# One transformer stack on a Trainium2 core: expert loops with the empty turns first, attention's blocks taken out at another step, and the output product in three split passes

**Profiler page.** One profiled execution on the slowest core, in us unless ns is written; L12 is line 12 of the kernel. 1 busy time (PEld: TensorE's weight loads), 2 busy tenths in 40 slices (PEclk: granted clock), 3 DMA queues, 4 the chain that ended last, 5 costly groups with the idle time before them and its releaser, 6 DMA issues. The chain is left out here.

```text
span 3442.8 us, 62670 instructions
## 1 busy us (share of the span) xinstructions
PE 3169.4 (92%) x15900; PEld 2438.0 (71%) x15901; DVE 2074.3 (60%) x3567; ACT 1588.6 (46%) x2094; POOL 898.3 (26%) x772
## 2 busy tenths in 40 slices
PE   7889999998889999999999958887998999999996
PEld 6745545454467789999999943334787999999995
DVE  4266656563376456666666648997664666666663
ACT  2224444444221155655555646633123555655553
POOL 0010000000011233333433323432113333333332
PEclk9979999999999999999999979998999999999998
DMA  5421111111220167776776540014115777777654
GB/s 179 121 56 39 38 39 38 39 38 36 92 81 13 65 176 173 168 170 162 178 177 168 127 130 13 28 58 168 37 42 143 182 178 184 169 170 175 161 136 108
DMA packets 139561, 383.46 MB, mean 111 GB/s; under 512 B 21488, under 2 KB 22256, under 8 KB 135408
## 3 DMA queue, kind: packets, MB, share of 16 engines
q1 hardware_dynamic: 86832, 254.23, 23.8%
q0 software_dynamic: 52608, 127.69, 19.6%
HBM read 281.42 MB, written 104.63 MB: 112 GB/s over the span
## 5 line engine op out<-in xcount | busy, mean ns | idle before, releaser
L1691 DVE TENSOR_TENSOR first_lo<-first_raw,first_hi x232 | 562.6, 2425 | 95.2 <-ACT first_hi L1634 94.7
L1588 POOL DMA_INDIRECT acc_rows<-g_y,first_ids_out x232 | 375.0, 1616 | 931.7 <-ACT g_y L1645 664.7
L568 DVE TENSOR_REDUCE b_part_max<-b_p_ring 128x1 f32<-128x512 f32 (+3 forms) x640 | 360.1, 605 | 263.6 <-PE b_p_ring L655 161.8
L1634 ACT ACTIVATE first_hi<-first_raw x232 | 469.4, 2023 | 38.3 <-DMA first_raw<-in_expert_weights_dram 21.5
L542 ACT ACTIVATE b_probs<-b_p_cols 128x1024 f32<-128x1024 f32 (+1 forms) x320 | 269.2, 893 | 347.6 <-PE b_p_cols L673 347.6
L1684 DVE TENSOR_TENSOR g_hidden<-g_gate,g_p_up 128x352 f32<-128x352 f32 x232 | 120.8, 521 | 488.2 <-PE g_p_up L1751 483.8
L1749 PE MATMUL g_p_gate<-first_hi,g_rows_hi 128*128 x928 | 322.7, 348 | 19.3 <-issue 11.5
L1645 ACT ACTIVATE g_y<-g_p_y,first_rows_in 128x512 f32<-128x512 f32 x232 | 159.5, 688 | 357.3 <-PE g_p_y L1767 357.3
L1750 PE MATMUL g_p_gate<-first_lo,g_rows_hi 128*128 x928 | 303.2, 327 | 0.0
L1751 PE MATMUL g_p_gate<-first_hi,g_rows_lo 128*128 x928 | 301.9, 325 | 0.0
L1749 PE MATMUL g_p_up<-first_hi,g_rows_hi 128*128 x928 | 298.2, 321 | 0.0
(11 more groups left out here) (320 smaller groups left out, 6422.2 us busy)
## 6 DMA issues: line engine op xcount, KB each, us to landing
first_raw<-in_expert_weights_dram SPq DMA_DIRECT2D x248, 544.0 KB
acc_rows<-f_acc SPq DMA_DIRECT2D x34, 256.0 KB, 2.0
qk_hi<-a_hi SPq DMA_DIRECT2D x32, 256.0 KB, 2.6
qk_lo<-a_lo SPq DMA_DIRECT2D x32, 256.0 KB, 3.0
b_q_stack<-qk_hi SPq DMA_DIRECT2D x32, 256.0 KB
b_k_stack<-qk_hi SPq DMA_DIRECT2D x32, 256.0 KB
xn_rows<-f_xn SPq DMA_DIRECT2D x8, 1024.0 KB, 4.8
first_raw<-in_expert_weights_dram SPq DMA_DIRECT2D x2, 2176.0 KB, 9.1
```

The lines of the kernel that those rows point to most:

```text
L568: v.tensor_reduce(part_max[:, h, t % BT, c:c + 1], p_ring[:, ring, 0:w], AX.X, ALU.max).then_inc(rows_free, 1)
L1588: pool.indirect_dma_start(out=acc_rows, out_offset=bass.IndirectOffsetOnAxis(ap=ids_out[:, i:i + 1].bitcast(U32), axis=0), in_=y[:, n, :], ...
L1634: act.activation(hi[:, bass.ds(place, PIECE)], raw[:, bass.ds(source, PIECE)], ACT.Copy).then_inc(split_hi_ready, 1)
L1691: v.tensor_tensor(lo[:, bass.ds(place, PIECE)], raw[:, bass.ds(source, PIECE)], hi[:, bass.ds(place, PIECE)].bitcast(F32), ALU.subtract).t ...
```

**Starting point.**

| what | value |
|---|---|
| time, median of 3 | 3450.64 us (3445.78 to 3451.94) |
| the profiled execution's own time | 3444.55 us |
| its span in the trace | 3442.8 us |
| TensorE (PE) busy | 3169.4 us, 92% |
| VectorE (DVE) busy | 2074.3 us, 60% |
| ScalarE (ACT) busy | 1588.6 us, 46% |
| GpSimd (POOL) busy | 898.3 us, 26% |

**Task.**

```python
# attention, 16 heads of 32
att = einsum('bhqd,bhkd->bhqk', q, k) / sqrt(32)
att = softmax(where(causal, -1e9, att))
out = einsum('bhqk,bhkd->bhqd', att, v)      # heads
x = x + einsum('bsd,od->bso', out, w_out)    # output product
...
# experts: tokens sorted by expert, three products
g = ragged_dot(xs, w_gate, group_sizes)
u = ragged_dot(xs, w_up, group_sizes)
d = ragged_dot(silu(g) * u, w_down, group_sizes)
```

**Patch.**

- The first block of rows is loaded and its statistics taken tile by tile, ahead of the projection's weights.
- Attention's first stacks are loaded in halves of 1024 tokens, the q stacks from SyncE's queue and the k stacks from ScalarE's, and TensorE waits for the second half where it first needs it.
- VectorE takes a turned block out of the ring at the end of the step `m` in which it was turned; before, it did so at the end of step `m + 1`, after that step's reductions.
- During the last pair of heads, SyncE loads the output weights (into the memory of `values`) and the rows of x for the residual; before, the output product's stage loaded them itself.
- The output product splits weights and heads into high and low parts and makes three passes in f32r in place of one product in f32.
- The most turns that the experts' loop may have fall from 27 to 25, by a closer bound on the number of tiles. Turns that are not needed are skipped at the beginning of the loop and not at its end, with a remainder to number the others. TensorE's place of the weights of the tile before is loaded after the first up product is issued. GpSimd adds a tile's result one tile later, after the next gather.

The loops of ScalarE and VectorE change as GpSimd's does and are left out here.

```diff
-    def vector_stats(self, chain, b, x):
+    def vector_stats(self, chain, b, x, tile_loaded=None):
...
         for t in range(BT):
+            if tile_loaded is not None:
+                v.wait_ge(tile_loaded[t], 16)
             chain.step(v.bn_stats(self.stats[:, b, t, :], x[:, t, :]))
...
+        x_first = [k.sem(f"a_x_first{t}") for t in range(BT)]
         x_in_sem = [k.sem(f"a_x_loaded{b}") for b in range(NB)]
...
             def _(sp):
-                for b in range(NB):
+                for t in range(BT):
+                    sp.dma_start(x_in[:, t, :], x_rows[:, t, :]).then_inc(x_first[t], 16)
+                for i in range(3):
+                    sp.dma_start(raw(i), wqkv[:, :, part(i)]).then_inc(w_loaded, 16)
+                    sp.wait_ge(w_loaded, 16 * (i + 1))
+                for b in range(1, NB):
                     sp.dma_start(x_in[:, b * BT:(b + 1) * BT, :], x_rows[:, b * BT:(b + 1) * BT, :]).then_inc(x_in_sem[b], 16)
-                    if b == 0:
-                        for i in range(3):
-                            sp.dma_start(raw(i), wqkv[:, :, part(i)]).then_inc(w_loaded, 16)
-                            sp.wait_ge(w_loaded, 16 * (i + 1))
...
                 def normalize(b):
-                    v.wait_ge(x_in_sem[b], 16)
-                    norm.vector_stats(chain, b, x_in[:, b * BT:(b + 1) * BT, :])
+                    if b >= 1:
+                        v.wait_ge(x_in_sem[b], 16)
+                    norm.vector_stats(chain, b, x_in[:, b * BT:(b + 1) * BT, :], x_first if b == 0 else None)
                     norm.vector_rstd(chain, b)
...
         recip_ready = k.sem("b_recip_ready")
+        first_loaded = [k.sem(f"b_first_loaded{i}") for i in range(2)]
+        HALF = T // 2
+        x_loaded, wo_loaded = k.sem("b_x_loaded"), k.sem("b_wo_loaded")
         LOADED = HPAIR * 6 * 16
...
+        def load_first(eng, stack, offset, half):
+            at = slice(half * HALF, (half + 1) * HALF)
+            for h in range(HPAIR):
+                for part in range(3):
+                    source = (qk_hi, qk_hi, qk_lo)[part] if offset == 0 else (qk_hi, qk_lo, qk_hi)[part]
+                    eng.dma_start(stack[h][part * HD:(part + 1) * HD, at].bitcast(F32), source[offset + h * HD:offset + (h + 1) * HD, at]).then_inc(first_loaded[half], 16)
...
                     if is_first(n):
-                        load_stacks(0, 0)
-                        sp.wait_ge(loaded[0], LOADED)
+                        load_first(sp, q_stack[0], 0, 0)
+                        load_first(sp, q_stack[0], 0, 1)
+                        for half in range(2):
+                            sp.wait_ge(first_loaded[half], LOADED)
+                        sp.sem_inc(loaded[0], LOADED)
                         load_stacks(1, 1)
...
                         load_stacks(n + 1, 1 - i)
+                    else:
+                        sp.wait_ge(v_ready, NPAIR)
+                        sp.dma_start(values[:, 0:KD, :], wo).then_inc(wo_loaded, 16)
+                        for b in range(NB):
+                            sp.dma_start(resid[:, place_of(b):place_of(b) + BT, :], rows(x)[:, b * BT:(b + 1) * BT, :]).then_inc(x_loaded, 16)
                     for m in sorted(shift_at):
...
                 all_pairs(sp, pair)
+                sp.wait_ge(wo_loaded, 16)
+                sp.wait_ge(x_loaded, 16 * NB)
...
             def _(act):
+                for half in range(2):
+                    load_first(act, k_stack[0], D, half)
                 act.wait_ge(const, N_CONST)
...
                                 block_shift(n + 1 if ahead else n, max_at[m][0])
-                        if m - 1 in turn_at:
-                            j, behind = turn_at[m - 1]
+                        if m in turn_at:
+                            j, behind = turn_at[m]
                             if not behind:
-                                block_out(n, j, bank("out", m - 1))
+                                block_out(n, j, bank("out", m))
                             elif not is_first(n):
-                                block_out(n - 1, j, bank("out", m - 1))
+                                block_out(n - 1, j, bank("out", m))
...
                     if is_first(n):
-                        pe.wait_ge(loaded[0], LOADED)
+                        pe.wait_ge(first_loaded[0], LOADED)
                         for at, (kind, m, x) in enumerate(fill_order):
+                            if kind == "row" and x == 0 and row_steps[m] == (HALF // P, 0):
+                                pe.wait_ge(first_loaded[1], LOADED)
                             if at >= NRING:
...
-def stage_attn_out(k, x, wo, ident, heads, resid):
+def stage_attn_out(k, w, ident, heads, resid):
...
             return s.enter_context(nc.sbuf_tensor(name, shape, dt))
-        w = sb("c_w", [P, KD, D])
-        heads_t = sb("c_heads_t", [P, 2, KD, P])
+        w_hi = sb("c_w_hi", [P, KD, D], F32R)
+        w_lo = sb("c_w_lo", [P, KD, D], F32R)
+        heads_hi = sb("c_heads_hi", [P, 2, KD, P], F32R)
+        heads_lo = sb("c_heads_lo", [P, 2, KD, P], F32R)
         p_turn = s.enter_context(nc.psum_tensor("c_p_turn", [P, 2, KD, P], F32))
         p_mm = s.enter_context(nc.psum_tensor("c_p_mm", [P, 2, D], F32))
         with nc.Block() as block:
-            @block.sync
-            def _(sp):
-                sp.dma_start(w[:], wo).then_inc(w_loaded, 16)
-                for b in range(NB):
-                    sp.dma_start(resid[:, place_of(b):place_of(b) + BT, :], rows(x)[:, b * BT:(b + 1) * BT, :]).then_inc(x_loaded, 16)
...
             def _(act):
-                for t in range(NT):
+                def high_heads(t):
                     act.wait_ge(turned, t + 1)
...
                         act.wait_ge(product, t - 1)
-                    act.activation(heads_t[:, t % 2, :, :], p_turn[:, t % 2, :, :], ACT.Copy).then_inc(turned_copied, 1)
+                    act.activation(heads_hi[:, t % 2, :, :], p_turn[:, t % 2, :, :], ACT.Copy).then_inc(hi_ready, 1)
+                act.activation(w_hi[:], w, ACT.Copy).then_inc(w_hi_ready, 1)
+                for t in range(NT):
+                    high_heads(t)
...
             def _(v):
-                v.wait_ge(x_loaded, 16 * NB)
+                def low_heads(t):
+                    v.wait_ge(hi_ready, t + 1)
+                    v.tensor_tensor(heads_lo[:, t % 2, :, :], p_turn[:, t % 2, :, :], heads_hi[:, t % 2, :, :].bitcast(F32), ALU.subtract).then_inc(lo_ready, 1)
+                def add_rows(t):
+                    place = place_of(t // BT) + t % BT
+                    v.wait_ge(product, t + 1)
+                    v.tensor_tensor(resid[:, place, :], p_mm[:, t % 2, :], resid[:, place, :], ALU.add).then_inc(added, 1)
+                v.wait_ge(w_hi_ready, 1)
+                v.tensor_tensor(w_lo[:], w, w_hi[:].bitcast(F32), ALU.subtract).then_inc(w_lo_ready, 1)
+                low_heads(0)
                 for t in range(NT):
-                    v.wait_ge(product, t + 1)
-                    place = place_of(t // BT) + t % BT
-                    v.tensor_tensor(resid[:, place, :], p_mm[:, t % 2, :], resid[:, place, :], ALU.add).then_inc(added, 1)
+                    if t + 1 < NT:
+                        low_heads(t + 1)
+                    add_rows(t)
...
                     if t >= 2:
-                        pe.wait_ge(turned_copied, t - 1)
+                        pe.wait_ge(lo_ready, t - 1)
                     for c in range(KD):
...
                 turn(0)
-                pe.wait_ge(w_loaded, 16)
+                pe.wait_ge(w_lo_ready, 1)
                 for t in range(NT):
...
                         turn(t + 1)
-                    pe.wait_ge(turned_copied, t + 1)
+                    pe.wait_ge(lo_ready, t + 1)
                     if t >= 2:
...
                     for c in range(KD):
-                        m = pe.matmul(p_mm[:, t % 2, :], heads_t[:, t % 2, c, :], w[:, c, :], start=(c == 0), stop=(c == KD - 1))
+                        pe.matmul(p_mm[:, t % 2, :], heads_hi[:, t % 2, c, :], w_hi[:, c, :], start=(c == 0), stop=False)
+                        pe.matmul(p_mm[:, t % 2, :], heads_lo[:, t % 2, c, :], w_hi[:, c, :], start=False, stop=False)
+                        m = pe.matmul(p_mm[:, t % 2, :], heads_hi[:, t % 2, c, :], w_lo[:, c, :], start=False, stop=(c == KD - 1))
                     m.then_inc(product, 1)
...
 MIN_TILES = 2
-MAX_TILES = T * TOPK // P + MIN_TILES * E
+MAX_TILES = max(MIN_TILES * (E - m) + min(m * (T // P), (T * TOPK + (P - 1) * m) // P) for m in range(E + 1) if m * T >= T * TOPK - MIN_TILES * P * (E - m))
 TILES = MAX_TILES
...
+        def turn_of(r, n_turns):
+            return (r + n_turns) % MAX_TURNS
...
                     gather(t, t)
-                for t in range(2):
-                    add(t, t, t)
+                add(0, 0, 0)
+                empty = MAX_TURNS - n_turns
                 with pool.Fori(0, MAX_TURNS) as r:
```

(51 more changed lines are left out.)

**Predicted.** TensorE was taken to bound the kernel nearly everywhere (92% busy); the terms summed to -54 us, taken as -50 since a later wait may close part, giving 3401 us, range 3384 to 3422.

**After the run.** The kernel now needs 1.6% less time.

| | before | after |
|---|---|---|
| time, median | 3448.21 us (4 runs, 3444.66 to 3451.94) | 3395.03 us (4 runs, 3394.4 to 3395.17) |
| span in the trace | 3442.8 us | 3392.6 us |
| TensorE busy | 3169.4 us, 92% | 3145.8 us, 93% |
| GpSimd busy | 898.3 us, 26% | 1034.5 us, 30% |

The ratio is 0.9844 (95% interval 0.9831 to 0.9857): 53 us faster, inside the range of 3384 to 3422 us. The sum came out near the forecast of 3401 us, but its terms did not. The table takes, from both traces, when the work at each border starts; the last column is what the forecast gave to that stretch.

The account below looks back on a forecast made before the run.

Parts of the forecast that it names:

- Attention's stops: Attention: taking the turned block straight after its step removes nearly all of 27.5 us of TensorE waits in 30 stops: -25 us.
- The output product: Output product: three passes bring each of 16 tiles from 4.0 us to some 3.3 us, transposes included: -11 us.
- the loads that moved into attention: Weights and rows load during the last pair of heads; the weights' split takes the place of that wait: -1 us.
- The experts' loop: Both experts' layers: -8 us from skipped turns moved to the front, -4 us from shorter gaps at turns' starts.
- The last down product: End of each experts' layer: its 4.97 us wait behind eight skipped turns goes: -4 us a layer, -8 in all.
- The empty turns in front: Experts' loop: skipped turns moved to the front fall where TensorE waits anyway for weights; counted within the -8 us.
- The turns' starts: Experts' loop: the 0.34 us gap at a turn's start, 38 times, may halve: -4 us.
- the way to the other side: Experts' tiles: remainder by 25 stalls TensorE 0.3 us for each of 232 tiles, +70, time 3470 us; chance of slower 0.04.
- The start of attention: Attention's first score product: stack halves on two queues let the constants, ready near 176.5, end the wait: -4 us.
- The layer norm by tiles: Projection's start: the first layer norm taken tile by tile: -1 us.

**Why the prediction was right in its sum and wrong in its terms.**

The kernel went from 3448 to 3395 us, and the main cause is one line of VectorE's order in attention. A turned block sat in one of three PSUM banks until VectorE had reduced a further step; TensorE stood still 30 times for it. With this order alone put back, the kernel took 3431.0 us, 36 us more than the 3395.0 of the changed kernel, and the stretch from the first to the last column scores 635.9 us where it is 599.6. The output product is the second cause, 13.5 us by the traces. The experts' loop, two of whose changes were forecast to bring 12 us, brought 0.7: they brought some 26 us, and two costs that the forecast did not have took as much away.

**Attention's stops: right mechanism, too small.** The prediction took 25 us from the 27.5 us of idle time that the matmul rows show ahead of the stops. They cost 36. The term was sized by the wrong row: the idle time of TensorE's weight loads for the same 30 stops was 39.4 us, 1.3 us a stop and not 0.9. Matmuls of 512 columns follow each other in 0.23 us while each is drawn as 0.39 us long; at a stop the drawn end of the last one hides part of the standstill. The Trainium skill, "Perfetto Trace Analysis", Tensor Engine Instruction (MATMUL, LD_WEIGHTS), says that a matmul's end in the profile is estimated from its size and is no measurement; the trace agrees, with 27.5 us on the one row, 39.4 on the other and 36.3 measured.

**The output product: right size, wrong split.** The prediction gave 11 us to the three passes and 1 us to the loads that moved into attention. With the product alone put back to f32 the kernel took 3402.3 us. The stage takes 71.2 us before, 63.4 with f32 and loads moved, 57.7 with the passes: 7.8 us by the loads, 5.7 by the passes. Without the wait for the weights the first product starts 1.3 us into the stage and not 6.0, and all products run at full clock, which saves 3.0 us more. The splits put a wait of 3.6 us back, and the first matmuls behind it run at half the clock (0.43 us apart and not 0.23). The prediction set the wait for the load against the wait for the splits and left out the slow matmuls behind both.

**The experts' loop: two gains sized too small, two costs left out.** Both stages, kernel after less kernel before, from their traces:

| part of an experts' stage | first | second |
|---|---|---|
| third tile, where the empty turns now stand | +6.7 | +6.8 |
| the 113 tiles that follow | -7.6 | -7.4 |
| TensorE's end, behind the last turning of rows | -5.6 | -5.6 |
| ScalarE's last result to the last add | +7.2 | +6.0 |
| the rest | -0.8 | -0.4 |
| whole stage | -0.1 | -0.6 |

*The last down product.* The prediction took 4 us a stage for the wait of 4.97 us ahead of it. The wait fell to 1.18 us, and the matmuls behind it, which ran at half the clock, run at the full one: 5.6 us a stage.

*The empty turns in front, the step that failed.* The prediction said that there they fall where TensorE waits anyway for weights. They do not fit there. TensorE stood still for 3.3 us ahead of the third tile before, and for 9.6 us after, with six empty turns; with twelve it was 15.4 us. Each costs about 1.0 us in front, and none of the six was hidden. That is a loss of 6.7 us for 5.6 gained.

*GpSimd's late add* was not in the prediction at all: GpSimd adds each tile's result one tile later. Each add then waits for the landing of the one before, and the last add starts 6.9 to 8.2 us after ScalarE's last result where it was 0.9 us. What TensorE had gained by the end of the stage, 6.8 us in the first and 6.1 in the second, is given back there. With GpSimd's add alone back in its own place the kernel took 3384.2 us, 11 us less.

*The turns' starts: right, but sized at a third.* The prediction read 0.34 us of idle time at a turn's start, 38 times, and hoped for 4 us. The first tile of a turn took 0.6 us more than the others, again more than the idle time shows. After the change it takes 0.3 us more in the mean (0.1 to 0.5), 12 us less over both stages; with the empty turns last it takes nothing more. TensorE's loop in that kernel differs from the one before the change only in that the place of the weights of the tile before is loaded later, so this load is the likely cause of the 0.6 us, though no run changed it alone. The 0.3 us that are left come with the empty turns in front, with their remainder and their new test, which were not taken apart; with GpSimd's add back in its place only 0.1 us is left. The remainder is nothing like the 0.3 us for each tile that the prediction named as the way to the other side: a tile is 6.69 us before and after.

With the empty turns alone moved back to the end the kernel took 3369.4 us, 26 us less than the changed one. In each stage that is 6.6 to 6.9 us at the third tile and 4.8 to 4.9 over the tiles that follow. TensorE is done 4.5 and 4.0 us later at the end, but the last add lags behind by 2.4 and 2.7 us and not by 8.2 and 6.9, so this costs nothing.

**The start of attention: half right.** The first score product came 4.4 us sooner in the stage, as forecast at 4 us. But the path to the first column scores goes over the shifts' trip through DRAM, which SyncE issues behind the loads of the next stacks, 3 us after the shifts are there; TensorE ran ahead and stood still for 3.8 us. The gain is 0.7 us. Another order of these loads was not tried.

**The layer norm by tiles: wrong sign.** The prediction had the first block's statistics tile by tile at 1 us less. The first product started 1.7 us sooner, and the last one 2.9 us later. VectorE's first low part of a result, for which TensorE waits at its fifth product, came no sooner than before, so TensorE stood still for 2.9 us and not 1.2, and came back at half the clock, a granted clock of 0.55 of the upper level from 37 to 44 us. With the first loads alone as before the stage's last product started at 162.3 us and not 165.4, and the granted clock there was 1.00; in six traces with the loads by tiles it started at 164.1 to 166.9 us. The Trainium skill, "TensorE: Matmul & The Clock Gate", The HAM clock gate, lists two levels, 1.2 and 2.4 GHz; the trace agrees, with matmuls 0.43 us apart and 0.23 us apart.

So attention gave 11 us more than forecast and the experts' loop 11 us less, and the two cancelled. That the time landed where the forecast had it is luck in this part.

**What to carry to other kernels.**

Size a stop of TensorE by the distance of starts, not by the idle time of the matmul, which here left out a quarter (27.5 us of 36.3); the idle time of the weight load came nearer (39.4 us). Add what the matmuls behind the stop cost if the clock falls. Work that is taken from the end of a loop is only gone if the place that it moves to has room for all of it, and if no engine behind the bottleneck has been made later by the same change: look at who issues the last instruction of the stage. Where a first wait is made shorter, look at the next one on the same engine, since it can grow by as much: in the projection 1.7 us at the start became 1.7 us at the next stop.

**What the runs showed of the hardware.**

- An empty turn of a loop whose body is skipped costs TensorE's sequencer about 1.0 us when it stands in front (9.63 and 9.79 us of standstill with six, 15.37 and 16.41 with twelve). At the end it is about 0.4 us by the one pair there is (4.11 us with six, 4.97 with eight), so most of that wait is not the turns' own. Why a skipped turn in front costs more than twice as much stays open. Packets of the instruction queues fall into the gap in front (five or six, whether with six or twelve turns, and eight in the one gap of 17.35 us) and none with the empty turns last.
- In the projection's stage a stop of TensorE of 2.4 us left the granted clock at its upper level, and one of 2.9 us at the same place was followed by the lower one, for some 6 us of matmuls. 12 matmuls 0.43 us apart in place of 0.23 and 4 turnings 0.21 in place of 0.11 cost 2.9 us, as much as the stop itself.
- Scatter-adds to DRAM that wait for each other's landing start 5.2 us apart at the least beside this stage's loads and gathers, and the last two of a stage 5.2 to 5.6 us apart. GpSimd keeps up with tiles of 6.7 us, but an add that the program puts a tile behind stays 6 us behind ScalarE's result in the median, where it was 0.9.
